# Cross attention in 32 units of 256 queries in place of 16 of 512

## What was changed

A unit is a pair of heads with 256 queries: 32 units of 26 ticks. A score bank of 512 columns now holds two key tiles of 256 queries each, so the exponentials stay 512 wide, and a score step of two key tiles has four matmuls of 256 columns. Each step has one tick in place of two, and one undivided value step of four matmuls. Eight ticks run ahead in place of six. In the start the 51 value tiles are spread over 28 ticks in place of 51, and the key projections come at every other tick. The negated maxima come from one VectorE reduction, and GpSimd splits them into two bf16 parts. Folding is done once for a head pair, by a product with a selecting matrix (c_heads) that adds the partial sums. The small changes: ScalarE's table for the square root is asked for behind the last sums, that for Gelu before the first Gelu, the first two products of the first expert (`ups`) go ahead of the router's transposes, and on GpSimd two operations of a later stage move between the chunks of a quantisation.

```diff
-NU = 2 * NPAIR
+QW = 256
+PARTS = NT // QW
+NU = PARTS * NPAIR
 NC = -(-KV // HALF)
-TICKS = 4 * NC
-AHEAD = 6
+TICKS = 2 * NC
+AHEAD = 8
 IMAGE_FROM = 4
 STEPS = -(-KT // 2)
 PROBS = 12
-EXPS = 2 * KT
+EXPS = 2 * STEPS
 FLIP_AT = 2
 TICK = 496
-FLIP_EXP = 4 * ((TICKS - AHEAD) // 2) + 2
+FLIP_EXP = 2 * (TICKS - AHEAD) + 3
...
     def score_bank(u, e):
-        return LAST[e % 6] if u == NU - 1 else S[e % 3]
+        n = u * EXPS + e
+        return LAST[n % 3 if e < 2 else (e + 1) % 6] if u == NU - 1 else S[n % 3]
...
-        def fold(u):
-
-            if u:
-                pe.wait_ge(folded, u)
-            pe.wait_ge(sums_out, u + 1)
-            for qt in range(4):
-                ins = nc.tensor.transpose(FOLD[:, qt * P:(qt + 1) * P], x.ao[:, u, qt * P:(qt + 1) * P], m.ident[:])
+        def fold(g):
+
+            if g:
+                pe.wait_ge(divided, g)
+            pe.wait_ge(sums_out, PARTS * (g + 1))
+            for qt in range(TT):
+                u, lo = PARTS * g + qt // 2, (qt % 2) * P
+                ins = nc.tensor.matmul(FOLD[:, qt * W2:(qt + 1) * W2], x.ao[:, u, lo:lo + P], x.heads[:], start=True, stop=True)
             ins.then_inc(fold_ps, 1)
 
         def next_tick():
@@ -1092,66 +1103,65 @@
             u, n = ticks // TICKS, ticks % TICKS
             if u < NU:
                 max_tick(u, n)
-                if u and n == FLIP_AT - 1:
-                    flip(u - 1)
-            elif n == FLIP_AT - 1:
+            ticks += 1
+
+        def turn():
+
+            u, n = ticks // TICKS, ticks % TICKS
+            if u and n == FLIP_AT:
                 flip(u - 1)
-            ticks += 1
-
-        def score(u, t, h):
-            g, hf, e = u // 2, u % 2, 2 * t + h
-            n = u * EXPS + e
+
+        def score(u, j):
+
+            g, hf = divmod(u, PARTS)
+            e = 2 * j
+            n = u * EXPS + e + 1
             if u == NU - 1 and e >= 6:
                 pe.wait_ge(probs, n - 5)
-            elif u == NU - 1 and e >= 3:
+            elif u == NU - 1 and e >= 2:
                 pe.wait_ge(max_done, NU * TICKS)
+                if e == 4:
+                    pe.wait_ge(probs, u * EXPS)
             elif n >= 3:
                 pe.wait_ge(probs, n - 2)
-            rows = slice(64 * h, 64 * h + SPLIT_ROWS + 2)
-            nc.tensor.matmul(score_bank(u, e), x.ks[g % 2][rows, t * P:(t + 1) * P],
-                             x.qs[rows, g, hf * HALF:(hf + 1) * HALF], start=True, stop=True).then_inc(scores, 1)
-
-        def value_step(u, j, part):
-            n0 = u * EXPS + 4 * j
-            tiles = range(2 * j, min(2 * j + 2, KT))
-            cols = slice(0, HALF) if part is None else slice(part * HALF // 2, (part + 1) * HALF // 2)
-            if part != 1:
-                pe.wait_ge(probs, n0 + 2 * len(tiles))
-                if u and j == 0:
-                    pe.wait_ge(sums_out, u)
-            for t in tiles:
+            for t in range(2 * j, min(2 * j + 2, KT)):
                 for h in range(2):
-                    k = 2 * (t % 2) + h
-                    v = t * VW + (2 * (u // 2) + h) * (HD + 1)
-                    ins = nc.tensor.matmul(PV[32 * k:32 * k + 32, cols], vs[:, v:v + 32], x.prob[:, (n0 + 2 * (t % 2) + h) % PROBS, cols],
-                                           start=t < 2 and part != 1, stop=t >= KT - 2 and part != 0)
-            if part != 0:
-                ins.then_inc(values, 1)
+                    rows = slice(64 * h, 64 * h + SPLIT_ROWS + 2)
+                    lo = (t % 2) * QW
+                    ins = nc.tensor.matmul(score_bank(u, e + h)[:, lo:lo + QW], x.ks[g % 2][rows, t * P:(t + 1) * P],
+                                           x.qs[rows, g, hf * QW:(hf + 1) * QW], start=True, stop=True)
+                    if t == min(2 * j + 1, KT - 1):
+                        ins.then_inc(scores, 1)
+
+        def value_step(u, j):
+            n0 = u * EXPS + 2 * j
+            pe.wait_ge(probs, n0 + 2)
+            if u and j == 0:
+                pe.wait_ge(sums_out, u)
+            for t in range(2 * j, min(2 * j + 2, KT)):
+                for h in range(2):
+                    k, lo = 2 * (t % 2) + h, (t % 2) * QW
+                    v = t * VW + (2 * (u // PARTS) + h) * (HD + 1)
+                    ins = nc.tensor.matmul(PV[32 * k:32 * k + 32, 0:QW], vs[:, v:v + 32], x.prob[:, (n0 + h) % PROBS, lo:lo + QW],
+                                           start=t < 2, stop=t >= KT - 2)
+            ins.then_inc(values, 1)
 
         def attend(u, j):
-            tiles = range(2 * j, min(2 * j + 2, KT))
-            score(u, tiles[0], 0)
-            score(u, tiles[0], 1)
+
+            score(u, j)
             if u < NU - 1:
                 next_tick()
-                if u or j:
-                    value_step(*((u, j - 1) if j else (u - 1, STEPS - 1)), 0)
-            if len(tiles) > 1:
-                score(u, tiles[1], 0)
-                score(u, tiles[1], 1)
+            if u or j:
+                value_step(*divmod(u * STEPS + j - 1, STEPS))
             if u < NU - 1:
-                next_tick()
-                if u or j:
-                    value_step(*((u, j - 1) if j else (u - 1, STEPS - 1)), 1)
-            else:
-                value_step(*((u, j - 1) if j else (u - 1, STEPS - 1)), None)
-                if 4 <= j < 4 + NU - 1:
-                    fold(j - 4)
+                turn()
+            elif 4 <= j < 2 + 2 * NPAIR and j % 2 == 0:
+                fold(j // 2 - 2)
 
...
-        for n in range(TICKS):
+        tiles = 0
+        for n in range(TICKS + AHEAD):
             next_tick()
-            if n < KT:
-                value_tile(n)
-            if n % 5 == 1 and EARLY_KEYS + n // 5 < NC:
-                keys.project(pe, EARLY_KEYS + n // 5)
-        for n in range(AHEAD):
-            next_tick()
+            while tiles < KT and (TICKS + FLIP_AT) * tiles < KT * (n + 1):
+                value_tile(tiles)
+                tiles += 1
+            if n % 2 == 1 and EARLY_KEYS + n // 2 < NC:
+                keys.project(pe, EARLY_KEYS + n // 2)
+            turn()
         pe.wait_ge(v_sb, n_v)
         pe.wait_ge(v_ones, 2)
         for u in range(NU):
             pe.wait_ge(rows_in, 32 * (u + 1))
-            if u % 2 == 0 and u < 4:
-                pe.wait_ge(x.ones_in[u // 2], 32)
+            if u % PARTS == 0 and u < 2 * PARTS:
+                pe.wait_ge(x.ones_in[u // PARTS], 32)
             for j in range(STEPS):
                 attend(u, j)
-        value_step(NU - 1, STEPS - 1, None)
-        fold(NU - 1)
-        pe.wait_ge(divided, NU)
+        value_step(NU - 1, STEPS - 1)
+        fold(NPAIR - 1)
+        pe.wait_ge(divided, NPAIR)
...
+                w = HALF if e < 2 * (KT // 2) else QW
+                nc.scalar.activation(x.prob[:, n % PROBS, 0:w], score_bank(u, e)[:, 0:w], ACT.Exp, scale=scale).then_inc(probs, 1)
...
+        nc.scalar.activation(x.warm[:, 1:2], m.eps[:], ACT.Sqrt)
...
-                                    s4[:, :, :, 0:HD], r.rearrange("p (c h) -> p c h", h=2).unsqueeze(3).to_broadcast([P, 4, 2, HD]),
+                dve.wait_ge(hl_ready, u)
+            nc.vector.tensor_reduce(top[:], mx[:, u % 2], AX.X, ALU.max, negate=True).then_inc(top_ready, 1)
+
+        def fold(g):
+            dve.wait_ge(fold_ps, g + 1)
+            s4 = FOLD[:, 0:TT * W2].rearrange("p (c h k) -> p c h k", c=TT, h=2)
+            r = rec[:, g % 2, :]
+            m.dve(dve, nc.vector.reciprocal(r.unsqueeze(2), FOLD[:, 0:TT * W2].rearrange("p (e k) -> p e k", k=HD + 1)[:, :, HD:HD + 1]))
+            nc.vector.tensor_tensor(att[:, :, 16 * g:16 * g + 16].rearrange("p c (h k) -> p c h k", h=2),
+                                    s4[:, :, :, 0:HD], r.rearrange("p (c h) -> p c h", h=2).unsqueeze(3).to_broadcast([P, TT, 2, HD]),
                                     ALU.mult).then_inc(divided, 1)
...
+        t2 = top[:].rearrange("p (h q) -> p h q", h=2)
+        for u in range(NU):
+            pool.wait_ge(top_ready, u + 1)
+            if u:
+                pool.wait_ge(mt_ready, u)
+            m.pool(pool, nc.gpsimd.tensor_copy(hl[:, :, 0, :], t2))
...
+            ups(0, 0, 2)
...
+            nc.scalar.activation(warm[:, 4:5], m.eps[:], ACT.Gelu)
```

More of the change, by code:

```diff
@@ L564, in img_finish, with quantise @@
         m.dve(dve, nc.vector.tensor_scalar(im.avg[:], im.avg[:], 1.0 / KV, None, ALU.mult))
-    def quantise(self, pool, layer):
+    def quantise(self, pool, layer, aside=None):
         s, im, m, nc = self, self.im, self.m, self.m.nc
@@ L574, in quantise @@
         for c, w in im.chunks:
+            if aside is not None and c == 10 * HALF:
+                aside()
             m.pool(pool, nc.gpsimd.tensor_scalar(im.wide[:, c:c + w], im.wide[:, c:c + w], im.inv[:], MAGIC, ALU.mult, ALU.add))
@@ L621, in __init__ @@
         self.kp = m.image.work
-        self.ao = sb("ao", [P, NU, HALF])
+        self.ao = sb("ao", [P, NU, QW])
```

(98 more changed lines are left out.)

13 lines of the change are left out of this document (7 added, 6 removed).

## What the kernel has to compute

```python
# x: 1 x 1024 x 128, y (ctx_768): 1 x 6404 x 96, 16 heads of 8
q = x @ wq.T + bq
k = y @ wk.T + bk
v = y @ wv.T + bv
q = q.reshape(B, SQ, N_HEADS, HEAD_DIM).transpose(0, 2, 1, 3)
k = k.reshape(B, -1, N_HEADS, HEAD_DIM).transpose(0, 2, 1, 3)
v = v.reshape(B, -1, N_HEADS, HEAD_DIM).transpose(0, 2, 1, 3)
score = jnp.einsum('bhqd,bhkd->bhqk', q, k) * scale
attn = jax.nn.softmax(score, axis=-1)
out = jnp.einsum('bhqk,bhkd->bhqd', attn, v)
out = out.transpose(0, 2, 1, 3).reshape(B, SQ, E)
return out @ wo.T + bo
```

## The kernel as it stood

| what | value |
|---|---|
| median of 3 runs | 1791.2 us (1790.78 to 1796.88) |
| the profiled execution: its time, its span | 1790.36 us, 1788.6 us |
| TensorE, VectorE, ScalarE, GpSimd busy | 1660.3, 1485.3, 1219.5, 271.4 us |
| VectorE maxima (L1272), 832 | 922.3 us, mean of one 1181 ns |
| ScalarE exponentials (L1258), 1632 | 883.9 us, mean of one 599 ns |
| TensorE value products (L1126), 6320 records | 527.2 us |
| TensorE maximum products (L1069), 1664 | 323.2 us |
| TensorE score products (L1111), 1632 | 316.1 us |

### Profiler output for the unedited kernel

How to read it: one execution, slowest core, us unless ns; L and a number is a source line. 1 busy time by engine, 2 the same in 40 slices (tenths; PEclk the granted TensorE clock), 3 DMA queues, 4 the chain that set the end, 5 groups by cost and what they waited for, 6 DMA issues and landing times. The chain is left out here.

```text
span 1788.6 us, 33397 instructions
## 1 busy us (share of the span) xinstructions
PE 1660.3 (93%) x13201; PEld 532.6 (30%) x13206; DVE 1485.3 (83%) x1823; ACT 1219.5 (68%) x2134; POOL 271.4 (15%) x218
## 2 busy tenths in 40 slices
PE   6989999999999999999999998999789989899698
PEld 3432222222222222222222233334433323232343
DVE  6789999999999999999999758594686676775645
ACT  3318999999999999999999985663353323234422
POOL 2310000000000000000000011604334334346000
PEclk9658999999999999999999997999989999999699
DMA  4104010020010200201130002120100000000010
GB/s 103 25 8 51 9 21 11 2 29 2 9 23 2 29 2 2 30 2 18 15 83 2 2 1 95 36 71 1 47 1 1 1 1 1 1 21 1 6 32 27
DMA packets 23717, 36.79 MB, mean 21 GB/s; under 512 B 6508, under 2 KB 18382, under 8 KB 22783
## 3 DMA queue, kind: packets, MB, share of 16 engines
q1 hardware_dynamic: 23560, 34.65, 10.1%
HBM read 22.55 MB, written 0.52 MB: 13 GB/s over the span
## 5 line engine op out<-in xcount | busy, mean ns | idle before, releaser
L1272 DVE TENSOR_REDUCE at_mx_sb<-ps 128x2 f32<-128x992 f32 (+1 forms) x832 | 922.3, 1181 | 19.0 <-PE ps L1069 16.7
L1258 ACT ACTIVATE ca_prob_sb<-ps 128x512 f32<-128x512 f32 x1632 | 883.9, 599 | 33.5 <-PE ps L1111 22.2
L1126 PE MATMUL ps<-ca_prob_sb,ca_vs_sb 128*32 128x256 f32 (+1 forms) x6320 | 527.2, 399 | 11.1 <-ACT ca_ao_sb L1210 7.3
L1069 PE MATMUL ps<-ca_ks_sb,ca_qs_sb 48*128 48x496 bf16 (+1 forms) x1664 | 323.2, 385 | 4.6 <-DVE at_mx_sb L1272 3.4
L1111 PE MATMUL ps<-ca_qs_sb,ca_ks_sb 50*128 50x512 bf16 x1632 | 316.1, 388 | 0.0
L2651 ACT ACTIVATE vl_prob_sb<-ps 128x1024 f32<-128x1024 f32 x104 | 104.9, 1009 | 198.0 <-PE ps L2536 192.2
L1126 PEld LDWEIGHTS ps<-ca_prob_sb,ca_vs_sb 128*32 128x32 f32 x6320 | 127.3, 108 | 339.2 <-ACT ca_prob_sb L1258 177.1
L1111 PEld LDWEIGHTS ps<-ca_qs_sb,ca_ks_sb 50*128 50x128 bf16 x1632 | 76.8, 93 | 327.8 <-ACT ca_prob_sb L1258 314.5
L2663 DVE TENSOR_REDUCE vl_mx_sb<-ps 128x2 f32<-128x1024 f32 (+1 forms) x112 | 126.2, 1146 | 53.4 <-PE ps L2514 53.1
L2768 POOL TENSOR_TENSOR vl_total_sb<-vl_total_sb,vl_prob_sb 128x512 f32<-128x512 f32 x96 | 135.4, 1410 | 153.2 <-ACT vl_prob_sb L2651 150.2
L447 POOL PARTITION_ALL_REDUCE im_wsc_sb<-is_sums_sb x1 | 0.5, 492 | 910.1 <-DVE is_sums_sb L440 910.1
(11 more groups left out here) (506 smaller groups left out, 1396.2 us busy)
## 6 DMA issues: line engine op xcount, KB each, us to landing
ca_ks_sb<-im_work_sb SPq DMA_DIRECT2D x14, 306.0 KB
mi_weights_sb<-m_w SPq DMA_DIRECT2D x16, 256.0 KB, 3.1
ca_ks_sb<-im_work_sb SPq DMA_DIRECT2D x14, 204.0 KB
im_work_sb<-ctx_T SPq DMA_DIRECT2D x1, 2401.5 KB, 13.4
mi_even_sb<-c_even SPq DMA_DIRECT2D x1, 2048.0 KB, 9.5
mi_anchors_sb<-c_odd SPq DMA_DIRECT2D x1, 2048.0 KB, 7.9
mi_anchors_sb<-c_odd_back SPq DMA_DIRECT2D x1, 2048.0 KB, 8.0
ca_ao_sb<-ctx_rows SPq DMA_DIRECT2D x3, 576.0 KB, 12.0
```

The lines of the kernel that those rows point to most:

```text
L1069: ins = nc.tensor.matmul(A[s % 2][:, h, 0:width], x.qs[64 * h:64 * h + SPLIT_ROWS, g, hf * HALF + qt * P:hf * HALF + (qt + 1) * P], x.ks[g ...
L1126: ins = nc.tensor.matmul(PV[32 * k:32 * k + 32, cols], vs[:, v:v + 32], x.prob[:, (n0 + 2 * (t % 2) + h) % PROBS, cols], start=t < 2 and p ...
L1258: nc.scalar.activation(x.prob[:, n % PROBS, :], score_bank(u, e), ACT.Exp, scale=scale).then_inc(probs, 1)
L1272: nc.vector.tensor_reduce(mx[:, u % 2].rearrange("p (h t) c -> p h t c", h=2)[:, :, qt, c:c + 1], A[s % 2][:, :, 0:width], AX.X, ALU.max). ...
```

## Forecast, written ahead of the run

VectorE's maxima were taken to set the middle's pace, with gains only at the ends: last exponential 8 us earlier, square root table 1.28, others a little; 9.5 us in sum, giving 1781 us, between 1767 and 1805.

## Measured

The kernel now needs 2.6% more time.

The changed kernel takes 1843.73 us (median of 4 runs, 1838.74 to 1844.41), the kernel before 1794.04 us beside it: ratio 1.0265, 95% interval 1.0246 to 1.0285. It is 2.65% slower. The profiled execution has a span of 1837.0 us, where the one before had 1788.6: 48.4 us more.

What follows compares the result with a forecast made beforehand.

Steps and rivals of the forecast that it cites:

- the middle of the cross attention: Cross attention, from the first exponential at 122 us to the last unit's start at 1030: predicted 908 us.
- The start: Before the first exponential: 34 maximum products ahead instead of 58, counted as 11 us, so 122 us instead of 133.4.
- the rest of the kernel: Outside the cross attention: the square root table loaded early saves 1.28 us, the other small changes a little.
- the 31 turns of the maxima: Cross attention: 31 turns in place of 15, named as a possible cost without a separate size.
- the doubled score matmuls with their weight loads: Cross attention: 1,632 more score matmuls with weight loads, named as a possible cost without a separate size.
- a value step that waits for the exponential just before it: Cross attention: this wait, in every step, named as a possible cost without a separate size.
- half a unit is 26.7 us: End of cross attention: exponentials at 0.517 us each take 26.7 us, ending at 1057 instead of 1064.8, 8 us earlier.
- The pace of the middle: Middle of cross attention: 1.115 us a maximum, 798 remaining maxima in 890 us, plus 9 us for 31 single reductions.
- the strongest way to the other side: Cross attention: 0.03 us more in each of 806 steps makes TensorE set the pace, adding 24 us: 1805 us.

## Looking back

### Why the prediction was wrong

The forecast was 1781 us, 10 us less than before, with chances that leaned to faster. The kernel takes 1843.73 us, 2.65% more, outside the range that ended at 1805. Two terms of the sum failed: the middle of the cross attention was to take 908 us and took 945.6, and the last unit's exponentials were to take 26.7 us and took 61.5. The start and the rest of the kernel came out 9 and 6 us better than counted.

**The main cause: each of 31 unit boundaries costs a wait that the old grain hid.** TensorE may begin a unit's value products only when ScalarE has copied the sums of the unit before, and the copy was left behind the unit's fourth exponential. In the old grain the first four exponentials were one step, and TensorE had already made the scores for the fifth and sixth when it came to the value step that waits; it waited 0.45 us, and ScalarE had work at once (its next wait was 0.16 us). In the new grain four exponentials are two whole steps, and the value step that needs the copy stands ahead of the scores that ScalarE needs next. TensorE waited 1.33 us, ScalarE 1.14 and VectorE 1.24 us at each boundary; with the copy moved behind the second exponential, and nothing else, VectorE's wait fell to 0.15 us, a unit from 30.45 to 29.38 us, the middle from 945.6 to 912.8, and the kernel from 1843.7 to 1802.4 us. Behind the third exponential it took 1827.4 (a single run). The prediction never followed the copy of the sums through the new step order. What it named as possible costs in the middle were the 31 turns of the maxima, the doubled score matmuls with their weight loads, and a value step that waits for the exponential just before it; its sum gave all of them nothing, and the copy was not among them.

The Trainium skill, "TensorE: Matmul & The Clock Gate", section "Part 2: What happens when you issue a matmul", says that TensorE pulls weight loads ahead but keeps its matmuls in program order. The trace agrees: the scores of the new unit's third step needed nothing from the copy and still came 0.57 us behind the value step that did (605.42 after 604.85).

**The step "half a unit is 26.7 us" failed.** The prediction let the last unit, of half the length, take half of the old one's time. That took the old last unit's rate, 0.517 us an exponential, although the old folds (the sums of each unit turned and gathered by TensorE) were hidden there in a step of 2.1 us. The folds did not halve with the unit: 64 blocks of 128 x 128 are folded in either kernel, now beside 26 steps of 1.03 us of exponentials. Further, each block became a general product in place of a transpose: eight in 1.96 us at the clock 1.0 and 3.60 us at 0.50, four transposes 0.66 us. The last unit's exponentials took 61.5 us; with 16 folds of four transposes alone put back, 39.7 us and the kernel 1820.3 us; with the copy moved as well, 36.2 us.

The Trainium skill, page "TensorE: Matmul & The Clock Gate", section "Terms", gives trn2 a transpose mode that is four times faster for FP32. Here four transposes of 128 columns took 0.66 us and four products, with 18 columns each, 0.98 us at the same clock: 1.5 times, so the direction agrees; with such unequal columns these rows are no test of the size.

**The clock was left out.** While the last unit's folds ran (1064 to 1110 us), TensorE's granted clock was 0.50 (1.2 GHz) where it was 1.00 (2.4 GHz) in the old last unit. With the same products and a wait of 0.66 or 1.15 us ahead in place of 1.64 it fell too, after two folds. With transposes it fell behind the wait of 1.64 us and came back after 6.8 us, and with the wait of 0.66 us it stayed at 1.00. With the products it came back only after the last fold inside the unit. So the folds as eight products in a row go with the low level in that stretch, and it makes each 1.8 times as long: two steps with a fold take 6.63 us at the low level and 4.02 at the full one, and 2.96 with two folds of four transposes. By these rows (an estimate) the low level costs seven times 2.6 = 18 us, and the product form itself seven times 1.1 = 7 us, together the 25 us between 61.5 and 36.2. That form and grouping changed together leaves open which of them brings the low level.

**The start was mis-sized, on the good side.** Predicted for the first exponential were 122 us, measured 113.1, against 133.4 before. The sum left the 51 value tiles at the time that they had, 0.73 us each, as they lay one by one between maximum products. Two tiles back to back take 1.15 us (83.24 to 84.39), not 1.46: 23 such pairs save about 7 us. The other 2 us are not traced.

**The pace of the middle was right once the wait is gone.** Predicted were 1.115 us a maximum and 908 us from the first exponential to the last unit; with the copy moved it took 912.8 us. The doubled score matmuls did not pace: their busy time grew by 11 us in all, and between boundaries a maximum takes 1.102 us, 1.100 before. What was named as the strongest way to the other side, 0.03 us more in every step, is not what happened; the time was lost at the boundaries and in the last unit.

**The rest of the kernel gained 7.0 us where 1.3 and "a little" were counted.** In the four other runs of the new grain, whose edits do not touch it, it took 715.5 to 720.9 us where the changed kernel took 716.8 and the kernel before 723.8, so some 3 to 8 us are gained. From the last exponential to the first Gelu of the experts it took 25.7 us in place of 31.8. The square root table and the Gelu table are loaded ahead, and the first products of an expert stand ahead of the router's transposes; the runs do not separate the parts.

With both repairs the kernel takes 1789.17 us, 0.9949 of the kernel before (0.9928 to 0.9969): 7.8 us less, near the 10 us that were forecast. That nearness is partly luck. By the traces the start gained 20 us where 11 were counted, and the last unit 17 where 26 were; and its folds are in the old form.

### What to carry to other kernels

When the grain of a pipelined loop changes, take every operation that is placed by a count (behind the fourth exponential, every second step) and ask again what stands between it and the one that waits for it. On an engine that keeps its order, a wait that stands ahead of the next stage's input goes round from engine to engine, and then none is full. Its mark here: in 100 us of the middle VectorE fell from 99.0 to 95.5 us busy, TensorE from 97.5 to 95.2 and ScalarE from 95.4 to 92.5, with unchanged times of the instructions. And before a stage is halved, list what is hidden in it; work that keeps its size comes out at the end.

### What the runs showed of the hardware

- In the stretch with the folds by fp32 products (128 x 128 stationary, only 18 moving columns, eight in a row between score and value products) TensorE was busy for all of 46 us by the profile, and yet the granted clock was 0.50 there; with transposes of the same blocks, four in each step, and a busy share of 23.6 of 26 us it was 1.00. A full busy row does not mean a full clock. In all three runs with these products the full clock came back 4.6 to 6.7 us after the last of them inside the unit, with the score and value products going on.
- A stall of 1.64 us at the end of the maxima was followed by the low clock level in two runs (fp32 value products of 256 columns longer, 1.08 us in place of 0.64), and for transposes it came back after 6.8 us. Behind stalls of 1.15 and 0.66 us in that place, the clock stayed at 1.00 until two folds by products had run (with transposes to the end of the unit), and behind the 1.33 us at each boundary in the middle it stayed at 1.00 throughout (100 us of it, 400 to 500, show 1.00).
- Two fp32 value tiles back to back cost 1.15 us at the clock 0.50, one alone between two maximum products 0.73: the second of a pair adds 0.42 us.
- The changed kernel and its four edited forms have the same code ahead of the attention, and yet their profiled executions reach the first maximum at 52 us (two) or at 57 us (three). Nine runs of the kernel with the copy behind the second exponential fall into two groups, five at 1801.6 to 1802.4 us and four at 1805.9 to 1806.9. Why stays open.
